# Six batches of rows ahead, squares for two more pairs of contexts, signs on ScalarE, the fill reordered and the last batches written out by hand

## The diff under test

- AHEAD is 6. SyncE loads x(t+6) in slot t, after context and mask, and waits for x1 of batch t-2. The mask of the first pair is loaded before x(2).
- `squares` covers the pair of batch 4, loaded in the fill, and the last pair (62, 63), whose blocks begin 6 rows early (`sq_skip`) to stay inside the tensor. TensorE's keys of the first two pairs remain.
- The signs of the weight come from ScalarE (Sign, with the row sums from the accumulator) in place of three VectorE steps. VectorE scales rows 2 and 3 and GpSimd rows 4 where ScalarE did; ScalarE's own begin with batch 5 in slot 2.
- The fill: VectorE's cast of the identity is moved behind logits 1; TensorE begins M with the half of W that is there, transposes xs(0) between the two halves of M, and has 5 + 4 warm-up transposes there in place of 6 + 5, and none before and after logits 1 (2 + 3). In slot 2 the values come before the transposes of the signs.
- MOVE_END is NB: batches 60 to 63 are also transposed as fp32r.
- Slots 63 to 66 are replaced by written-out code. The pipeline ends with slot 62, whose FFN of batch 60 is left out and follows. Logits 63 run alone, directly after slot 62. Values, x1, x1_hi, x1_lo, FFN and store of batch 63 go by halves (one row j each), in PSUM banks that are free by then. VectorE sums both rows of batches 62 and 63 itself (`whole_sum`); batch 61 is summed by ScalarE and GpSimd alone and stored last.

The diff, cut to what is spoken of:

```diff
-AHEAD = 5
+AHEAD = 6
...
         def squares(t0, n):
-            return not isinstance(t0, int) or 6 <= t0 + n < NB - 2
+            return not isinstance(t0, int) or t0 + n >= 4
         def sq_landed(t0, n):
-            return t0 * (G * DMA // 4) + G * DMA * (n // 4 - (n % 4 == 0))
+            return t0 * (G * DMA // 4) + G * DMA * (n // 4)
+        def sq_skip(t0, n):
+            return H * B - 2 * K if isinstance(t0, int) and t0 + n == NB - 2 else 0
...
-        END = NB + 3
+        END = NB - 1
         MOVE_FIRST = 6
-        MOVE_END = NB - 4
+        MOVE_END = NB
...
+        last_halves = (xt_ps[:, :, 0:P], l_ps[:, 0:C * P].rearrange("p (c s) -> p c s", c=C))
+        last_values = (pv_ps[:, 0], ctx_ps[:, 0:D])
+        last_ffn = (pt_ps, ctx_ps)
...
-                    keys = ctx_cols[i][bass.ds((t0 + n) * K, H * B)].rearrange("(h s) e -> s h e", s=B)
+                    keys = ctx_cols[i][bass.ds((t0 + n) * K - sq_skip(t0, n), H * B)].rearrange("(h s) e -> s h e", s=B)
...
             load_x(0, 1)
+            load_mask(0, 0)
             load_x(0, 2)
-            load_mask(0, 0)
             load_ctx(0, 2)
             load_x(0, 3)
             sp.dma_start(wf_raw[:], w_ffn.rearrange("(c p) i -> p c i", c=C)).then_inc(wf_loaded, DMA)
             load_x(0, 4)
             load_mask(0, 2)
+            load_x(0, 5)
+            load_squares(0, 4, range(G))
...
-                if exists(t0, r + AHEAD):
-                    at_least(sp, x1_done, t - 2)
-                    load_x(t0, r + AHEAD)
                 if r % 2 == 0 and exists(t0, r + 4):
                     at_least(sp, pv_psum, t - 2)
                     at_least(sp, negmask_done, t - 2)
                     load_ctx(t0, r + 4)
                     load_mask(t0, r + 4)
+                if exists(t0, r + AHEAD):
+                    at_least(sp, x1_done, t - 1)
+                    load_x(t0, r + AHEAD)
...
-                    at_least(sp, keys_done, t + 4 if not isinstance(t, int) or t >= 4 else 0)
+                    at_least(sp, keys_done, t + 4 if not isinstance(t, int) or t >= 2 else 0)
...
+            sp.wait_ge(y_done, NB - 3)
+            sp.wait_ge(y_last_done, NB - 3)
+            store_whole(NB - 4)
+            sp.wait_ge(y_done, NB - 1)
+            store_whole(NB - 2)
+            for j in range(T):
+                sp.wait_ge(y_done, NB + j)
+                sp.dma_start(out_rows[NB - 1, :, j], y[:, (NB - 1) % R, j]).then_inc(y_stored[(NB - 1) % R], DMA)
+            sp.wait_ge(y_last_done, NB - 1)
+            store_whole(NB - 3)
...
+            def scale_rows(n):
+                pool.wait_ge(shift1_done, n - 3)
+                pool.wait_ge(xs0_done, n)
+                pool.wait_ge(xs1_done, n)
+                pool.wait_ge(xt_psum, n - 3)
+                for j, done in enumerate((xs0_done, xs1_done)):
+                    pool.tensor_scalar(xs[:, n % R, j], x_in[:, n, j], rstd[:, norm1_at(n), 0, j:j + 1],
+                                       shift1[:, n % R, j:j + 1], ALU.mult, ALU.add).then_inc(done, 1)
             norm1(0)
             norm1(1)
             pool.wait_ge(mask_loaded[0], DMA)
             negmask(0)
+            norm1(2)
             negmask(1)
-            norm1_scaled(2)
-            norm1_scaled(3)
+            norm1(3)
             pool.wait_ge(mask_loaded[1], DMA)
             pool.wait_ge(logits_done, 1)
             negmask(2)
             norm1_scaled(4)
+            scale_rows(4)
+            norm1_scaled(5)
...
+                first = exists(t0, r + 3) and not late
...
+            norm2(NB - 3)
+            last_sum(0, NB - 4)
+            norm2(NB - 2)
+            last_sum(0, NB - 3)
+            norm2(NB - 1)
+            pool.wait_ge(ffn_scaled_done, NB - 1)
+            pool.tensor_tensor(y[:, (NB - 3) % R, 0], ffn_scaled[:, (NB - 4) % 2], x1[:, (NB - 3) % R, 0],
+                               ALU.add).then_inc(y_last_done, 1)
...
+            transposed_half(0)
             m_step(1, 0, 2, pt_ps)
-            transposed_half(0)
...
+                if isinstance(t0, int) and t0 + n < 4:
+                    act.activation(x_t[:, n % 2], xt_ps[:], ACT.Identity, bias=one[:, 0:1]).then_inc(xt_done, 1)
...
-            scale_rows(0, 2)
             act.wait_ge(tanh_ready, 1)
             transposed_p(0, 0)
+            exps(0, 1)
             transposed_x(0, 2)
-            exps(0, 1)
+            def signs(c):
+                act.activation(wf_sign[:, c], wf_raw[:, c], ACT.Sign,
+                               accum_out=row_sum[:, C + c:C + c + 1]).then_inc(sign_done, 1)
             m_step(0, 1, 3)
+            act.wait_ge(wf_loaded, DMA)
+            signs(0)
             m_step(1, 1, 4, ffn_ps[1])
-            scale_rows(0, 3)
+            signs(1)
...
-                if second:
-                    scale_rows(t0, 4)
...
-                if third:
-                    scale_rows(t0, 5)
...
-                if exists(t0, r + 3) and not second:
+                if exists(t0, r + 3):
...
+            transposed_p(0, NB - 2)
+            scaled_ffn(0, NB - 4)
+            high(0, NB - 3)
+            exps(0, NB - 1)
+            transposed_p(0, NB - 1)
+            scaled_ffn(0, NB - 3)
+            act.wait_ge(y_last_done, NB - 3)
+            act.activation(ffn_scaled[:, (NB - 4) % 2], ffn_ps[0][:, 0:D], ACT.Copy,
+                           scale=c2[:, (NB - 3) % R, 0:1]).then_inc(ffn_scaled_done, 1)
+            high(0, NB - 2)
+            act.wait_ge(ffn_psum, NB - 2)
+            for j, half in enumerate(last_halves):
+                act.wait_ge(x1t_psum, NB + j)
+                act.activation(x1_hi[:, (NB - 1) % 2, :, j * P:(j + 1) * P], half, ACT.Copy).then_inc(hi_done, 1)
...
-            dve.wait_ge(ident_ready, 2)
-            dve.tensor_copy(ident_r[:], ident[:]).then_inc(ident_r_ready, 1)
...
+            scale_rows(0)
             stats1(0, 1)
-            scale_rows(0)
...
-            def signs():
-                dve.wait_ge(wf_loaded, DMA)
-                dve.wait_ge(prep_step, prepared(dve.tensor_scalar(wf_neg[:], wf_raw[:], 0.0, None, ALU.is_lt)))
-                return prepared(dve.scalar_tensor_tensor(out=wf_sign[:], in0=wf_raw[:], scalar=0.0, in1=wf_neg[:],
-                                                         op0=ALU.is_gt, op1=ALU.subtract))
-            def sign_sums(k):
-                dve.wait_ge(prep_step, k)
-                return prepared(dve.tensor_reduce(row_sum[:, C:2 * C], wf_sign[:], AX.X, ALU.add))
...
+            scale_rows(2)
             stats1(0, 3)
             logits_there(1)
             logits(1)
-            signs_step = signs()
+            dve.wait_ge(ident_ready, 2)
+            dve.tensor_copy(ident_r[:], ident[:]).then_inc(ident_r_ready, 1)
+            gates()
+            stats1(0, 4)
             prob_recip(0, 0)
-            sums_step = sign_sums(signs_step)
             residual1(0, 0)
-            centred_signs(sums_step)
-            stats1(0, 4)
+            scale_rows(3)
+            centred_signs()
+            keys_turn(0, sq_landed(0, 4), 3)
+            stats1(0, 5)
...
-                if late:
-                    stats1(t0, 5)
...
+            logits_there(NB - 1)
+            logits(NB - 1)
+            stats2(0, NB - 3)
+            first_sum(0, NB - 4)
+            prob_recip(0, NB - 2)
+            low(0, NB - 3)
+            residual1(0, NB - 2)
+            stats2(0, NB - 2)
+            prob_recip(0, NB - 1)
+            dve.wait_ge(recip_done, NB)
+            dve.wait_ge(y_last_done, NB - 4)
+            for j in range(T):
+                dve.wait_ge(pv_psum, NB + j)
+                dve.scalar_tensor_tensor(out=x1[:, last, j], in0=last_values[j], scalar=recip[:, last, j:j + 1],
+                                         in1=x_in[:, (NB - 1) % N, j], op0=ALU.mult, op1=ALU.add).then_inc(x1_done, 1)
+            dve.wait_ge(x1_done, NB + 1)
+            dve.wait_ge(ve_done, NB + 2)
+            moments(x1, last, norm2_at(NB - 1), 1, stats2_done)
+            low(0, NB - 2)
+            for j in range(T):
+                dve.wait_ge(hi_done, NB + j)
+                dve.tensor_tensor(x1_lo[:, (NB - 1) % 2, :, j * P:(j + 1) * P], last_halves[j],
+                                  x1_hi[:, (NB - 1) % 2, :, j * P:(j + 1) * P].bitcast(F32),
+                                  ALU.subtract).then_inc(lo_done, 1)
+            def whole_sum(n, j, psum, ffn):
+                i = n % R
+                dve.wait_ge(ffn_psum, ffn)
+                dve.wait_ge(c2_done, n + 1)
+                dve.wait_ge(y_stored[i], landed(0, n - R, R))
+                dve.scalar_tensor_tensor(out=y[:, i, j], in0=psum[:, 0:D], scalar=c2[:, i, j:j + 1], in1=x1[:, i, j],
+                                         op0=ALU.mult, op1=ALU.add).then_inc(y_done, 1)
+            for j in range(T):
+                whole_sum(NB - 2, j, ffn_ps[j], NB - 1)
+            for j in range(T):
```

(57 more changed lines are left out.)

128 lines of the change are left out of this document (82 added, 46 removed).

## The program it belongs to

```python
q = layernorm(x) @ W.T + b                      # W 256 x 256
logits = q @ ctx.T + (1 - mask) * -1e9          # 256 x 77
x = x + tanh(g_xattn) * softmax(logits) @ ctx
x = x + tanh(g_ffn) * layernorm(x) @ sign(weight).T
```

## The kernel as it stood

| | |
|---|---|
| timed, median of three | 283.9 us (283.67 to 284.15) |
| the profiled execution | 282.84 us, of which the span is 280.6 |
| TensorE matmul busy | 273.2 us (97%) |
| TensorE weight load, overlapping | 262.0 us (93%) |
| VectorE / ScalarE / GpSimd busy | 243.5 (87%) / 242.6 (86%) / 179.0 us (64%) |
| mean granted clock of TensorE | 0.999 |
| DMA | 63.14 MB, mean 225 GB/s |

### Its profile

How to read it: one execution, slowest core, us unless ns; L and a number is a source line. 1 busy time by engine, 2 the same in 40 slices (tenths; PEclk the granted TensorE clock), 3 DMA queues, 4 the chain that set the end, 5 groups by cost and what they waited for, 6 DMA issues and landing times.

```text
span 280.6 us, 9180 instructions
## 1 busy us (share of the span) xinstructions
PE 273.2 (97%) x2230; PEld 262.0 (93%) x2230; DVE 243.5 (87%) x751; ACT 242.6 (86%) x712; POOL 179.0 (64%) x463
## 2 busy tenths in 40 slices
PE   7999999999999999999999999999999999999993
...
GB/s 163 301 176 40 268 267 221 256 263 238 220 275 264 250 243 260 254 249 256 271 256 244 248 256 251 263 254 251 264 235 268 245 250 260 262 160 75 40 75 112
DMA packets 60769, 63.14 MB, mean 225 GB/s; under 512 B 23952, under 2 KB 37328, under 8 KB 60752
## 3 DMA queue, kind: packets, MB, share of 16 engines
...
## 4 chain that ended last, share of the span: by engine, by line
PE 91%; SPq 2%; issue 2%; DMA 1%; POOL 1%; DVE 1%; ACT 1%; POOLq 0%; DVEq 0%; ACTq 0%
PE ffn_ps L861 20%; PE pv_ps L777 19%; PE l_ps L823 15%; PE ctx_ps L711 11%; PE x1t_ps L829 9%; PE xt_ps L738 5%; PE pt_ps L768 5%; PE x1t_ps L717 2%; PE xt_ps L741 1%; DMA xs_r<-xs 1%; SPq L241 1%; PE l_ps L756 1%; PE ctx_ps L696 1%; ACT xs L399 0%; SPq L250 0%
## 5 line engine op out<-in xcount | busy, mean ns | idle before, releaser
L823 PE MATMUL l_ps<-m_sb,x_t 128*128 128x77 f32 x496 | 75.5, 254 | 0.1
L823 PEld LDWEIGHTS l_ps<-m_sb,x_t 128*128 128x128 f32 x496 | 72.7, 191 | 0.5 <-issue 0.5
L307 POOL TENSOR_TENSOR rstd<-ve,minus_half 128x4 f32<-128x4 f32 (+1 forms) x69 | 67.2, 973 | 5.4
L829 PE MATMUL x1t_ps<-ident,x 128*128 128x128 f32 x256 | 68.9, 273 | 0.0
L399 ACT ACTIVATE xs<-x_in,shift,rstd 128x256 f32<-128x256 f32 x124 | 67.1, 591 | 0.0
L777 PE MATMUL pv_ps<-ctx_v,p_t 77*128 77x256 f32 x256 | 66.1, 380 | 0.1
L303 POOL TENSOR_TENSOR ve<-st,eps 128x4 f32<-128x4 f32 (+1 forms) x69 | 13.8, 201 | 78.5 <-DVE st L527 78.5
L618 DVE SCALAR_TENSOR_TENSOR x<-pv_ps,recip,x_in 128x256 f32<-128x256 f32 x128 | 55.4, 474 | 0.9 <-PE pv_ps L777 0.8
L527 DVE BATCH_NORM_STATS2 st<-x_in 128x6 f32<-128x512 f32 x64 | 44.0, 687 | 7.3 <-DMA x_in<-in_x_dram 7.1
L352 POOL TENSOR_TENSOR y<-ffn_scaled,x 128x256 f32<-128x256 f32 x64 | 47.0, 734 | 2.5 <-ACT ffn_scaled L462 1.0
L861 PE MATMUL ffn_ps<-wf_t,x_hi 128*128 128x256 f32 x256 | 47.2, 307 | 1.0 <-ACT x_hi L468 0.7
...
## 6 DMA issues: line engine op xcount, KB each, us to landing
x_in<-in_x_dram SPq DMA_DIRECT2D x64, 256.0 KB, 2.9
out_dram<-y SPq DMA_DIRECT2D x64, 256.0 KB, 2.2
xs_r<-xs SPq DMA_DIRECT2D x54, 256.0 KB, 2.4
...
ctx_sq<-in_ctx_dram SPq DMA_DIRECT2D x112, 40.0 KB, 2.3
wq_raw<-in_L_xattn_W_dram ACTq DMA_DIRECT2D x1, 256.0 KB, 3.8
wf_raw<-in_L_ffn_weight_dram SPq DMA_DIRECT2D x1, 256.0 KB, 7.5
```

The costliest lines, as they stand in the source:

```text
L307: pool.tensor_tensor(rstd[:, i, kinds], ve[:, i, kinds], minus_half[:, kinds], ALU.pow).then_inc(rstd_done, 1)
L823: ins = pe.matmul(l_ps[:, j * K:(j + 1) * K], x_t[:, r % 2, c, j * P:(j + 1) * P], m_sb[:, c, r % R], start=(c == 0), stop=(c == C - 1))
L829: ins = pe.transpose(x1t_ps[:, c, j * P:(j + 1) * P], x1[:, (r - 2) % R, j, c * P:(c + 1) * P], ident[:])
```

## Forecast, written ahead of the run

TensorE was taken to set the pace. Gains of 1.2 (steady part), 1.6 (fill), 0.97 (last slots) and 1.2 us (drain) sum to 5.0, from the profiled 282.84 to 277.9; median forecast 278.8, range 276.9 to 281.4.

## Timing with the edit

New time over old: 0.984, so faster.

The changed kernel takes **279.25 us** in the median of four runs (277.95 to 280.29) against 284.02 (283.67 to 285.23) for the kernel before beside it: a ratio of 0.984, with a 95% interval of 0.980 to 0.987. The forecast was 278.8, in a range from 276.9 to 281.4. The profiled execution took 277.95 us with a span of 276.2; before, 282.84 and 280.6. So the span became 4.4 us shorter, and what lies around it 0.4 to 0.5: it is 1.75 to 1.81 us in the four runs of the changed kernel. Of the runs further down, 287.50 us of "before with part 1" and 283.60 us of "last slots undone" fell in a slower state and stand in no median, range or ratio.

What follows compares the result with a forecast made beforehand.

Steps and rivals of the forecast that it cites:

- part 1: Steady slots: loading x six batches ahead removes holes from late x loads; 1.2 us, bounds 0 to 1.5.
- part 2: Fill: reordered first operations, scalings, signs and keys bring slot 3 and slots 3 to 5 forward; 1.6 us, bounds 0.3 to 2.2.
- Cost nil: Steady slots: SyncE's newer wait for x1 is over 0.6 us or more before it is reached, so costs nothing.
- the holes have another cause, as the 0.2 us for xs has: Steady slots: lower bound for the earlier x loads, a gain of 0 if late x does not make the holes.
- VectorE holds the fill: Rival: VectorE or the loads hold the fill, whose gain is 0.3 us; total gain 3.0, so 280.9 us; chance 0.20.
- Part 3: Last four slots: fp32r transposes and no keys transposes for the last pair; 0.97 us, bounds 0.6 to 1.0.
- Part 4: Drain: 0.76 us before batch 63's probability transposes, 0.8 after, 0.4 charged for stores; 1.2 us, bounds 0 to 1.8.
- The median: Median lay 1.06 us above the profiled run: as fixed offset it becomes 278.9, as holes up to 1 us less.
- Table loads: Rival: ScalarE loads another table for Sign and the first again for Exp; 2.6 us on the path, 281.5 us; chance 0.07.
- Slower by the wait: Rival: SyncE's newer wait holds load_x, delaying squares and moves; 0.15 us per slot would give 286.7 us; chance 0.05.

Runs made afterwards that it cites:

- before with part 1: The kernel before, with only x loaded six batches ahead, behind context and mask, and its wait one batch newer: 285.11 us, ratio 1.0046 to before.
- last slots undone: The changed kernel with batches 60 to 63 transposed as fp32 and the last pair's keys made by TensorE again: 279.99 us.
- part 1 undone: The changed kernel with x(t+5) loaded in slot t, ahead of context and mask, with the older wait: 278.51 us, ratio 0.9822 to before.
- pair 4 on TensorE: The changed kernel with the squares of batch 4's pair taken back, TensorE and ScalarE making its keys in slot 2: 280.25 us.
- rows 2 and 3 on ScalarE: The changed kernel with rows 2 and 3 scaled by ScalarE again, the signs staying on ScalarE: 281.05 us.
- AHEAD 7: The changed kernel with x loaded seven batches ahead, the load waiting for x1 of batch t-1: 317.75 us, ratio 1.1245 to before.

## Looking back

### Why the prediction was right, and where it was wrong

The time lay 0.45 us above the forecast and well inside the range, and the profiled execution, 277.95, met the sum's 277.9. That agreement is partly luck: part 1 gave 0.8 less than its term, and part 2 with 0.3 and the time around the span with 0.4 to 0.5, which no term had, made up for it.

- **Part 1, the mis-sized term: 1.2 us forecast, 0.37 in the profile, nothing that the experiments can tell from 0.** The step that failed is "I take 1.2, near the upper end, because the waits on x are 2.8 of the 3.0 us named", with "Cost nil" beside it. A wait of VectorE reaches TensorE with a part of its length only: of the four waits before, the two longest stand behind holes of 0.62 and 0.35 us, and in the changed kernel 0.23 and nothing is left in those slots. But part 1 has a cost: with the load behind context and mask x lands 0.5 us and the moves 0.1 to 0.3 us later, and late moves kept making holes, 0.59 us in slot 17 of the changed kernel (0.40 there before). I had passed over the 0.2 us that TensorE itself waited for a move. With part 1 alone the kernel before has no wait for x in slots 6 to 58 and 1.7 us of holes; with part 1 undone the steady part is as before and the median no higher. The lower bound that I had written, "the holes have another cause, as the 0.2 us for xs has", is nearest to what came of it, though not as the cause of the old holes.
- **Part 2: 1.92 for 1.6.** The schedule held at its three points up to slot 3 (12.52, 15.60, 20.54). Slots 3 to 5 took 8.16 us, two steady slots take 8.07: of the 0.3 us of waiting that I put there for VectorE 0.1 came. VectorE had 0.84 us more to do in 18 (my count: 0.4) and was idle before rows 2 for 0.44, waiting for GpSimd; and in the two kernels that take work from it, pair 4 on TensorE and rows 2 and 3 on ScalarE, the fill is longer. So the rival "VectorE holds the fill" falls. What I left out is that ScalarE's copy of the keys was about to become the bound: pair 4's squares are worth 1.4, not 0.44.
- **Part 3: 0.97 for 0.97**, each batch counted with its rows.
- **Part 4: 1.14 for 1.2.** pt_ps of batch 63 comes 6.31 us after slot 62's (266.28 - 259.97); my schedule had 6.64, the kernel before 7.40. From there to the last sum are 6.71, against 6.6. The stores took back 0.7 where I had charged 0.4; 0.43 of it is the queue place of batch 61, shown; that the rest is the burst of stores is not shown.
- **The median.** I read the 1.06 us between the profiled execution and the median before as an offset or as holes. The four runs of the changed kernel have spans from 276.2 to 278.5 at 1.8 us around them, so the difference lies within the span and is no fixed offset; the profiled one is the lowest of four. That it is holes is likely, not shown, since the other runs have no trace. If so, the median run has as many after (an estimate: 1.15 + 1.3) as before (1.5 + about 1). The gain in the medians, 4.8 us, is 1.92 + 0.97 + 1.14 and 0.4 from outside the span, which leaves about 0.3 for part 1 and chance.
- **Table loads** (0.07): one ACT_TABLE_LOAD in the trace, so Sign came with the table that Exp had. The Trainium skill (ScalarE: Activation LUTs, Table sets: the hidden batching unit) doesn't list Sign in the exp set; the trace decides that no switch happens here. The price of 2.66 us for a switch (the Trainium skill, ScalarE: Activation LUTs, What ACT_TABLE_LOAD costs) doesn't arise. A pass of 256 columns took 0.41 us and its sum 0.19, but they overlap: the next instruction starts 0.40 us after the pass (15.39 to 15.79), where I had estimated 0.6.
- **Slower by the wait** (0.05): not at AHEAD 6, and fully at AHEAD 7, so the cover that I had read off, 0.6 us, was real and is used up by one more batch.
